# Adaptive-norm block on one core: x1 written to the output, experts add their rows to it by indirect DMA, two groups in flight

## The edit

`after` runs with two buffers of most tiles, and the VectorE work of a group is split: its front (x1, h2) runs between the front and the back (choice, gates, ranks) of the group before. h2 is no longer stored; x1 plus the gated share of h2 is written to the output. The copies of the normalised rows, one for each of the two choices, are written by ScalarE and carry token, batch and gate behind the 256 channels. The second matrices are loaded behind all groups. In `experts`, GpSimd reads token, batch and gate out of each tile, gathers the row of gb for each token, and adds the weighed tile to the output with an indirect DMA that accumulates; each such DMA waits for the one before it. `combine` is gone, and tiles past the last real one take a null tile whose token numbers lie outside the output.

```diff
+PW = C + 3
...
-        x1_d = dram("x_after_attention", [N, C])
-        h2_d = dram("ffn_input", [N, C])
-        rows_d = dram("expert_rows", [E * REGION, C])
-        eo_d = dram("expert_out", [ET * P, C])
+        rows_d = dram("expert_rows", [E * REGION + P, PW])
+        gain_d = dram("ffn_gain", [B, C])
...
-            combine(nc, sb, sem, eo_d, x1_d, h2_d, outf, mod_bc, gate, gather_at)
...
-                load(0)
-                with sp.Fori(0, GROUPS - 1) as g:
-                    load(g + 1)
-                    load_expert(g)
-                    store(g)
-                load_expert(GROUPS - 1)
-                store(GROUPS - 1)
+                sp.dma_start(w_o[:, :, :], wo.rearrange("(a p) n -> p a n", p=P)).then_inc(o_in, DMA)
+                for g in range(GROUPS):
+                    load(g)
+                for e in range(E):
+                    sp.dma_start(w_all[:, e, :].rearrange("p (k c) -> p k c", k=FC),
+                                 w2[e].rearrange("(k p) c -> p k c", p=P)).then_inc(w_in, DMA)
...
+                def times_gain(g):
+                    pool.wait_ge(h2_done, g + 1)
+                    need(pool, base_done, g)
+                    pool.tensor_tensor(hb[:, :, :], h2[:, g % 2, :, :], over(mod_bc[:, g // GB, 3, :], 1, G),
+                                       ALU.mult).then_inc(hb_done, 1)
...
+                EARLY = 3
+                for g in range(GROUPS):
+                    rsqrt(g, 0)
+                    if g > 1:
+                        send(g - 2, range(EARLY, TOP * G))
+                    name_rows(g)
+                    rsqrt(g, 1)
+                    times_gain(g)
+                    if g > 0:
+                        send(g - 1, range(EARLY))
+                send(GROUPS - 2, range(EARLY, TOP * G))
+                send(GROUPS - 1, range(TOP * G))
...
+                def normalise(g):
+                    act.wait_ge(nb_done, g + 1)
+                    need(act, sent[g % 2], ALL * (g // 2))
+                    for j in range(G):
+                        for t in range(TOP):
+                            act.activation(pay[:, g % 2, t, j, 0:C], h2[:, g % 2, j, :], ACT.Identity,
+                                           scale=rstd[:, g % 2, 1, j:j + 1], bias=nb[:, g % 2, j:j + 1]).then_inc(xh_done, 1)
...
+                def store(g):
+                    act.wait_ge(base_done, g + 1)
+                    act.dma_start(outf[tokens(g), :].rearrange("(j p) c -> p j c", p=P), base[:, g % 2, :, :]).then_inc(base_out[g % 2], DMA)
...
+                for g in range(GROUPS):
+                    residual(g)
+                    if g > 0:
+                        choose(g - 1)
+                    ffn_input(g)
+                    if g > 0:
+                        gates(g - 1)
+                        places(g - 1)
+                        start_output(g - 1)
+                    offsets(g)
...
                     need(sp, xT_done, j - 1)
+                    need(sp, gate_done, j - 1)
                     sp.dma_start(xg[:, k, :], rows_d[ds(row, P), :]).then_inc(x_in[k], DMA)
                     need(sp, h_done, 2 * (j - 1))
                     sp.dma_start(w1_t[:, k, :, :], w1[ds(e, 1)].rearrange("a (k p) f -> p (a k) f", p=P)).then_inc(w1_in[k], DMA)
...
-                def body(j, k):
-                    pool.wait_ge(y_done, j + 1)
-                    pool.dma_start(eo_d[ds(j * P, P), :], yo[:, k, :]).then_inc(y_out[k], DMA)
+                def describe(j, k):
+
+                    pool.wait_ge(x_in[k], DMA * (half(j, k) + 1))
+                    need(pool, y_out, DMA * (j - 1))
+                    pool.tensor_copy(name[:, k, :], xg[:, k, C:C + 2].bitcast(I32)).then_inc(name_done, 1)
+                    pool.tensor_copy(gate[:, k, :], xg[:, k, C + 2:C + 3]).then_inc(gate_done, 1)
+                    pool.wait_ge(name_done, j + 1)
+                    pool.indirect_dma_start(gain[:, k, :], None, gain_d[:, :],
+                                            bass.IndirectOffsetOnAxis(ap=name[:, k, 1:2].bitcast(U32), axis=0)).then_inc(gain_in[k], DMA)
+
+                def add_rows(j, k):
+                    pool.wait_ge(y_done, j + 1)
+                    need(pool, y_out, DMA * j)
+                    pool.indirect_dma_start(outf[:, :], bass.IndirectOffsetOnAxis(ap=name[:, k, 0:1].bitcast(U32), axis=0),
+                                            yo[:, k, :], None, bounds_check=N - 1, oob_is_err=False,
+                                            compute_op=ALU.add).then_inc(y_out, DMA)
+
+                describe(0, 0)
+
+                def body(j, k):
+                    describe(j, k)
+                    add_rows(j - 1, 1 - k)
...
-                    dve.tensor_tensor(yo[:, k, :], p_o[:, 0:C], b2_bc[:, ds(e, 1), :].rearrange("p a c -> p (a c)"),
-                                      ALU.add).then_inc(y_done, 1)
+                    dve.tensor_tensor(ys[:, k, :], p_o[:, 0:C], b2_bc[:, ds(e, 1), :].rearrange("p a c -> p (a c)"),
+                                      ALU.add).then_inc(s_done, 1)
+                    dve.wait_ge(gain_in[k], DMA * (half(j, k) + 1))
+                    dve.wait_ge(gate_done, j + 1)
+                    need(dve, y_out, DMA * (j - 1))
+                    dve.wait_ge(s_done, j + 1)
+                    dve.scalar_tensor_tensor(out=yo[:, k, :], in0=ys[:, k, :], scalar=gate[:, k, :], in1=gain[:, k, :],
+                                             op0=ALU.mult, op1=ALU.mult).then_inc(y_done, 1)
```

More of the change, by code:

```diff
@@ L173, in block_kernel @@
             attend(nc, sb, ps, sem, wq, wku, v_d, y_d, r_d, hT, latT, ident, causal)
[L174 to L185, removed]
-            combine(nc, sb, sem, eo_d, x1_d, h2_d, outf, mod_bc, gate, gather_at)
+        with ExitStack() as mem:
+            w_all = sb("w_all", [P, E, FC * C], ctx=mem)
+            w_in = sem("w_in")
+            with ExitStack() as late:
+                mod_bc = sb("mod_bc", [P, B, 4, C], ctx=late)
+                after(nc, sb, ps, sem, xf, outf, y_d, wo, wg, w2, w_all, w_in, rows_d, ident, mhalf,
+                      before_me, ones_bf, iota_e, base_e, mod_d, mod_bc, counts, idb, pad)
+            plan(nc, sb, ps, sem, rows_d, ones_bf, counts, pad, base_e, part, iota_t, steps, tri8, plan_e, plan_r)
+            experts(nc, sb, ps, sem, w1, w_all, w_in, rows_d, gain_d, outf, b2, ident, bias1, norm_g, norm_b,
+                    plan_e, plan_r)
 def opening(nc, sb, ps, sem, v):
@@ L278, in _ @@
                         sp.dma_start(v["mod_d"][:, :], rows[:, :]).then_inc(s_rowsout, DMA)
+                        sp.dma_start(v["gain_d"][:, :], rows[:, 5 * C:6 * C]).then_inc(s_rowsout, DMA)
                 for k in range(4):
                     sp.wait_ge(v_out[k], DMA * TILES // 4)
-                sp.wait_ge(s_rowsout, DMA)
+                sp.wait_ge(s_rowsout, 2 * DMA)
             @block.gpsimd
@@ L916, in after @@
         idf = sb("c_idf", [P, G, TOP], ctx=mem)
-        one = sb("c_one", [P, G, TOP, E], ctx=mem)
-        mark = sb("c_mark", [P, G, E], BF16, ctx=mem)
+        one = sb("c_one", [P, 2, G, TOP, E], ctx=mem)
+        mark = sb("c_mark", [P, 2, G, E], BF16, ctx=mem)
         msum = sb("c_msum", [P, E], ctx=mem)
+        gap = sb("c_gap", [P, G], ctx=mem)
+        eg = sb("c_eg", [P, G], ctx=mem)
+        dn = sb("c_dn", [P, G], ctx=mem)
+        gs = sb("c_gs", [P, G], ctx=mem)
         rank = sb("c_rank", [P, G, E], ctx=mem)
@@ L922, in after @@
         pos = sb("c_pos", [P, G, TOP], ctx=mem)
-        posu = sb("c_posu", [P, G * TOP], U32, ctx=mem)
-        p_o = ps("c_po", G * C, mem)
+        posu = sb("c_posu", [P, 2, G * TOP], U32, ctx=mem)
+        p_o = [ps(f"c_po{k}", G * C, mem) for k in range(2)]
         p_x = ps("c_px", KC * 512, mem)
@@ L927, in after @@
         p_k = ps("c_pk", 512, mem)
-        c_w = sem("c_w")
+        o_in = sem("c_o_in")
+        g_in = sem("c_g_in")
         bc_in = sem("c_bc_in")
         y_in = [sem(f"c_y_in{i}") for i in range(2)]
-        x_in = sem("c_x_in")
+        x_in = [sem(f"c_x_in{i}") for i in range(2)]
         o_done = sem("c_o_done")
+        o_taken = sem("c_o_taken")
         chain = sem("c_chain")
@@ L946, in after, with tokens @@
         pos_done = sem("c_pos_done")
-        sent = sem("c_sent")
-        LINKS = 42
+        gate_done = sem("c_gate_done")
+        base_done = sem("c_base_done")
+        base_out = [sem(f"c_base_out{i}") for i in range(2)]
+        sent = [sem(f"c_sent{i}") for i in range(2)]
+        ALL = TOP * G * DMA
+        def tokens(g):
+            return slice(g * (G * P), (g + 1) * (G * P))
         with nc.Block() as block:
@@ L952, in _ @@
             def _(sp):
[L953 to L957, removed]
                 def load(g):
@@ L968, in store @@
[L968 to L977, removed]
@@ L1004, in _, with rsqrt, name_rows @@
-                rounds(pool, body, GROUPS)
-                pool.wait_ge(sent, DMA * TOP * TILES)
```

(186 more changed lines are left out.)

280 lines of the change are left out of this document (82 added, 198 removed).

## What the kernel has to compute

```python
x = x + ga * attention(h)                          # "x1"; ga, sb, cb, gb: one row of 256 per batch
h = _layernorm(x) * (1 + cb) + sb                  # "h2", the input of the experts
scores = h @ Wg
w, idx = top_k(scores, 2); w = softmax(w)          # the two gates of a token
xhat = (h - mu) * rsqrt(var + EPS)
normed = xhat[None] * gamma[:, None] + beta[:, None]
hid = relu(einsum('end,edf->enf', normed, W1) + b1[:, None])
out = einsum('enf,efd->end', hid, W2) + b2[:, None] + h[None]
y = einsum('ne,end->nd', cw, out)                  # cw: gates at the chosen experts, else 0
return x + gb * y
```

## Baseline

| what | before |
|---|---|
| time, median of 3 (lowest to highest) | 2118.9 us (2117.43 to 2120.49) |
| profiled execution: time, span | 2121.44 us, 2119.5 us |
| PE / DVE / ACT / POOL busy, share of the span | 87% / 52% / 38% / 14% |
| granted TensorE clock, mean | 0.93 |
| stretch 1520 to 1980 us (experts): PE busy, clock, DMA share | 460.00 of 460.00 us, 1.00, 0.51 |
| stretch 2020 to 2040 us (combine): PE, DVE, POOL busy | 0.00, 7.03, 15.70 us |
| landing of the first matrix of an expert (1024 KB), of a tile's rows, of a tile's result, medians | 4.9, 3.3, 2.0 us |
| two indirect DMA issues of POOL in a row, start to start (1428.48 and 1429.75 us) | 1.27 us |
| last scatter of `after` issued, matmul of `plan` | at 1456.35 and 1464.51 us |

### Its profile

How to read it: one execution, slowest core, us unless ns; L and a number is a source line. 1 busy time by engine, 2 the same in 40 slices (tenths; PEclk the granted TensorE clock), 3 DMA queues, 4 the chain that set the end, 5 groups by cost and what they waited for, 6 DMA issues and landing times. The chain is left out here.

```text
span 2119.5 us, 46502 instructions
## 1 busy us (share of the span) xinstructions
PE 1840.6 (87%) x13484; PEld 1499.2 (71%) x13485; DVE 1106.1 (52%) x3526; ACT 800.0 (38%) x1952; POOL 305.1 (14%) x332
## 2 busy tenths in 40 slices
PE   7979999999999999999999477761999999999800
PEld 3447777777777777777778366651899999999700
DVE  5546666666666667666666155443233333333246
ACT  2346666666666666666666000000111111111100
POOL 1000101001011010110110123333000000000075
PEclk9989999999999999999999788885999999999955
DMA  4665565665655656656564566552555455455365
GB/s 164 256 171 133 139 173 137 155 155 134 167 145 143 166 135 164 148 140 166 139 150 104 166 199 218 188 166 80 190 191 176 175 190 179 174 189 179 107 218 178
DMA packets 249265, 346.85 MB, mean 164 GB/s; under 512 B 23740, under 2 KB 165796, under 8 KB 249096
## 3 DMA queue, kind: packets, MB, share of 16 engines
q1 hardware_dynamic: 229752, 296.60, 49.4%
q0 software_dynamic: 14544, 43.92, 5.6%
q10 hardware_dynamic: 4928, 5.82, 0.8%
HBM read 180.42 MB, written 65.17 MB: 116 GB/s over the span
## 5 line engine op out<-in xcount | busy, mean ns | idle before, releaser
L826 DVE CUSTOM_DVE_ANT_0 a_s<-a_ps,causal 128x640 f32<-128x640 f32 (+7 forms) x512 | 385.4, 753 | 304.4 <-issue 238.7
L780 ACT ACTIVATE a_p<-a_s,a_nmax 128x640 f32<-128x640 f32 (+7 forms) x512 | 398.8, 779 | 57.5 <-DVE a_nmax L826 50.1
L705 PE MATMUL a_ps<-a_ka,a_q 128*128 128x512 f32 (+2 forms) x768 | 352.4, 459 | 0.0
L720 PE MATMUL a_pt<-ident,a_p 128*128 128x128 f32 x2304 | 336.4, 273 | 0.1
L734 PE MATMUL a_py<-a_pT,a_v 128*64 128x128 f32 x4608 | 308.1, 278 | 0.9 <-issue 0.9
L720 PEld LDWEIGHTS a_pt<-ident,a_p 128*128 128x128 f32 x2304 | 272.0, 140 | 27.6 <-issue 0.6
L793 ACT COPY a_pT<-a_pt 128x512 f32<-128x512 f32 (+3 forms) x448 | 191.5, 457 | 257.9 <-PE a_pt L720 257.9
L734 PEld LDWEIGHTS a_py<-a_pT,a_v 128*64 128x64 f32 x4608 | 246.3, 136 | 43.8 <-issue 43.1
L1338 PEld LDWEIGHTS e_ph<-e_xT,e_w 128*128 128x128 f32 x2272 | 267.4, 194 | 7.3 <-issue 2.5
L1338 PE MATMUL e_ph<-e_xT,e_w 128*128 128x128 f32 x2272 | 268.1, 277 | 3.1 <-DMA e_w<-in_L_ffn_W_dram 2.1
L705 PE MATMUL a_ps<-a_kb,a_q 128*128 128x512 f32 (+2 forms) x768 | 261.7, 348 | 0.0
(11 more groups left out here) (161 smaller groups left out, 1469.6 us busy)
## 6 DMA issues: line engine op xcount, KB each, us to landing
e_w<-in_L_ffn_W_dram SPq DMA_DIRECT2D x71, 1024.0 KB, 4.9
values<-b_v SPq DMA_DIRECT2D x32, 512.0 KB, 2.9
a_v<-values SPq DMA_DIRECT2D x32, 512.0 KB, 4.1
a_q<-a_high SPq DMA_DIRECT2D x128, 128.0 KB, 3.1
a_q<-a_low SPq DMA_DIRECT2D x128, 128.0 KB, 3.0
a_ka<-a_high SPq DMA_DIRECT2D x128, 128.0 KB, 2.7
a_ka<-a_low SPq DMA_DIRECT2D x128, 128.0 KB, 2.6
a_kb<-a_high SPq DMA_DIRECT2D x128, 128.0 KB, 2.4
```

The source lines that it names most:

```text
L705: mm = pe.matmul(p_s[h][:, at:at + w], q_s[k][:, h, i * P:(i + 1) * P], keys[:, h, at:at + w], start=(part == 0), stop=(part == 1))
L720: mm = pe.transpose(p_t[at % 2][:, (j % 4) * P:(j % 4 + 1) * P], prob[:, u % 4, j * P:(j + 1) * P], ident[:, :])
L780: act.activation(prob[:, u % 4, 0:w], scor[:, u % 2, 0:w], ACT.Exp, scale=-1.0, bias=nmax[:, k, u:u + 1], accum_out=rsum[:, k, u:u + 1]).t ...
L826: dve.tensor_tensor_reduce(out=scor[:, h, 0:w], in0=p_s[h][:, 0:w], in1=causal[:, T - w:T], scale=-SCALE, scalar=3e38, op0=ALU.add, op1=AL ...
```

## On the chip

Change in run time: -1.6%.

The changed kernel takes 2083.68 us, median of 4 runs (2080.53 to 2089.13), against 2118.16 us for the kernel before in its runs beside it. The ratio is 0.9839, with a 95% interval of 0.9813 to 0.9864: faster by 1.6%, about 34 us. The profiled execution took 2089.13 us, its span is 2087.5 us.

The account below looks back on a forecast made before the run. The prediction took PE to limit the overlapped groups and a serial GpSimd ring to slow the PE-filled experts slightly. It summed 2119 - 103 - 48 + 41 = 2009, say 2005 us, with a range of 1945 to 2110 us.

Parts of the forecast that it names:

- No combination: Behind the experts: the 113 us combination gives way to about 10 us of VectorE pass, adding DMA and program end, saving 103 us.
- Two groups in flight behind the attention: Stage behind the attention: a serial chain of 29.3 us a group becomes 22.5 us, limited by PE with its loads, saving 48 us.
- The ring on GpSimd: Experts: serial copies, gather, adding DMA and its landing make about 7.9 us against 7.25 a tile, costing 41 us over 68 tiles.
- The 3.1 us: Experts: the ring's part besides the landing, two small copies, gather and adding DMA, with 1.27 us an issue.
- the forecast's warning: Experts: add landing in 7 us makes a 10.1 us ring, loses 194 us, time about 2160 us; chance of slower 0.18.

## Review

### Why the direction was right and the gain a third of the forecast

The change brought three things, and the forecast summed them as -103, -48 and +41 us; the traces show -105, -65 and +138.

- **No combination.** The forecast took 113 us from the last finished tile to the end, and left 10 for a last add. The trace has 113.1 before and 8.0 after. This term held.
- **Two groups in flight behind the attention.** The forecast saw a serial chain through one group of 29.3 us, which no engine filled, and took PE (TensorE) as the new limit at 22.5 us a group. The mechanism held and the size was too careful: a group takes 18.9 us, PE is busy for 29.29 of 30 us where it was 23.36, and its granted clock in that stretch is 0.89 where it was 0.82. I had carried the PE time over from a stretch in which PE paused and its clock was lowered: over seven groups PE was busy for 151.4 us at a clock of 0.82 in the kernel before, 21.6 us a group, and for 117.7 us at 0.94 in the changed one, 16.8 us a group. VectorE is nearly as full there, 114.4 us of 132.5. How much of that is the clock alone no run shows. The experts' first matmul came 65.3 us sooner.
- **The ring on GpSimd.** In the experts GpSimd copies token, batch and gate of a tile, issues the gather of its gb rows, issues the add of the tile before, and waits for that add to land before it copies again. The forecast saw this ring. The step that failed is its size: 3.1 us and a landing of 4.8 us, a ring of 7.9 us, or 41 us for the whole stage. Measured were 2.1 us and a landing of 7.2 us: 9.30 us a tile and 138 us for the stage. I had taken the landing between 2.4 and 5.3 us from plain scatters of earlier stages, and added something for the read of the target. That read was the wrong thing to add: with the rows written and not added they landed in 7.0 us. What surrounds the add in its own ring was left out: the forecast named that the loads of rows and first matrix hang on the ring, and charged nothing for their running beside the add. The 3.1 us held two issues, of which the add's own lies inside its landing, as that is measured from the start of the issue; so the forecast's warning, a landing of 7 us, came to a ring of 10.1 us where 9.30 was measured.

The direction was right by little. With the ring at its measured 138 us the forecast's two other terms, 151 us together, would have left a gain of 13 us. That the stage behind the attention won 17 us more than was forecast is luck, and half of the measured gain.

**The main cause of the measured outcome** is that serial ring. With the small tile of token numbers in four buffers, so that GpSimd does not wait for the landing of its last add ahead of the copies and the gather for the next tile, the same kernel with the same transfers took 1950.12 us, 134 us less, PE was busy for 380.00 of 380 us in the experts, and the experts took 520.0 us, as in the kernel before (520.1). The two other parts of the change thus bring about 169 us, and the ring gives back four fifths of it.

Why the landing in the ring is 7.2 us, each by one edit to the changed kernel (landings are medians from issue to arrival):

| edit | landing of gather, of add (us) | us a tile | time (us) |
|---|---|---|---|
| none | 6.2, 7.2 | 9.30 | 2083.7 |
| rows written, not added | 6.3, 7.0 | 9.2 | 2068.8 |
| plain store in place of the add | 6.2, 7.4 | 9.2 | 2070.6 |
| no gather | -, 4.9 | 7.32 | 1961.4 |
| gather from 128 copies of each row | 5.8, 5.7 | 8.07 | 2030.3, about 22 of them from a later start |
| no load of the first matrix beside it | 3.8, 3.8 | 7.24 | 1952.2 |
| four buffers, no wait ahead of the gather | 6.9, 4.6 | 7.24 | 1950.1 |

The accumulation costs about 0.2 us of landing. The gather issued 1.3 us ahead on the same queue costs 2.3 us, the 1 MB load of the next first matrix up to 3.4 us: without that load the add also starts about 2.6 us behind the gather, which may be a part of the 3.4. No run leaves out both, so what the two cost together is not shown. That load is on the ring too: SyncE waits for GpSimd's copy of the gate before it loads the next rows and, behind them, the matrix. So the load starts 0.4 us behind the gather and 0.9 us ahead of the add, and in every lap the transfers that the ring waits for run beside the largest load of the stage.

The Trainium skill says in "DMA: Bandwidth & Descriptors", section "Issuing engines are not separate DMA queues", that transfers run on the same 16 DMA engines and interleave whichever engine issued them. The trace agrees: without the load on SyncE's queue, the add on GpSimd's queue landed in 3.8 us in place of 7.2.

The Trainium skill says in "Collectives: The Full Stack", section "Stop ④ — SDMA + CCE: where bytes move and the add happens", that the DMA engine's adder works on the bytes as they stream through, which makes a step of a reduction "read-read-write with the add free in between". For the landing the runs agree: 7.2 us with the add, 7.0 without.

What stays open is the rest of the gather's cost. Spreading its reads over 128 copies of each row shortened the tile from 9.30 to 8.07 us but its own landing only from 6.2 to 5.8, so here the repeated reads of one row cost the transfers beside the gather more than the gather itself; why is not shown.

### What to carry to other kernels

Price a DMA that sits in a ring by what the same ring issues beside it and ahead of it on its queue, not by its median landing in another stage. Before an indirect add replaces a stage, look at which buffer makes the issuing engine wait for its landing: here a tile of 2 numbers a partition in two buffers cost 134 us. And where a stage is a serial chain at a lowered clock, take the busy time of its limiting engine from a stretch at full clock when you price the overlap: here 22.5 us a group were forecast and 18.9 measured.

### What the runs showed of the hardware that was not expected

- An indirect DMA that accumulates 128 rows of 1 KB into HBM landed as fast as one that overwrites them (7.2 and 7.0 us in the same place), though its issue on GpSimd took 1.60 us against 1.02.
- A plain store of 128 KB landed in 2.0 us in the kernel before, where it was issued 4.9 us behind a load of 1 MB that landed in 4.9 us. It took 7.4 us where it was issued 1.0 us behind a gather of 128 rows and 0.5 us behind such a load.
- The share of time in which the DMA engines are busy was no measure of their being the limit: at 0.76 with 198 GB/s PE ran without a gap, at 0.60 with 154 GB/s it was idle for 16% of the time.
